# A six-stage decoder on eight cores: constants' transfers moved among ring chunks, the causal mask added on VectorE, context keys prepared earlier, recurrent halves in banks of their own

### What is the reference?

```python
x = _layernorm(x + self_attention(x))                 # 16 heads of 128, causal
x = _layernorm(x + context_attention(x, ctx))         # 16 query heads, 4 key groups, RMS-normed q and k
x = _layernorm(x + recurrent_attention(x))            # 16 heads of 16, causal, factors per column
x = _layernorm(x + differential_attention(x))         # 32 maps of 8
x = _layernorm(x + cross_attention(x, ctx))           # 16 heads of 128
x = _layernorm(x + mixture_of_experts(x))             # 32 experts, top 8
# self_attention, per head
scores = jnp.einsum('bqhe,bkhe->bhqk', q, k) / ATTN_SCALE
scores = jnp.where(causal, scores, IGNORE)
attn = jax.nn.softmax(scores, axis=-1)
# context keys
k = _rmsnorm((encoder_hidden_states @ Wk + bk).reshape(...), kn_w)
```

### What was edited?

Four parts. (1) The constants for later stages are issued behind ring chunks 9, 10, 11, 12, 14, 17 and 18, not ahead of chunk 8. (2) In the first stage the mask is no longer a bf16 matmul into the score bank: VectorE adds it to the scores, writes the negated result to SBUF and takes the minimum in the same instruction; ScalarE's exponential reads that with scale -1, and the score bank comes free at the maximum. (3) Gain, root and scaling of the context keys and their transposes and copy are done in the first stage's tail. (4) In the recurrent stage each half of queries and keys gets its own bank and signal, the value projection comes behind the first scores, and the waits are per half. Ten filler matmuls in the differential stage go.

```diff
-                pe.wait_ge(exp_ready, 2 * h)
-            pe.matmul(score[:, 0:3 * P], st.identb, st.mask[:, 0:3 * P], start=True, stop=False)
-            pe.matmul(score[:, rows[0]], qT[s][:, tile_cols(0)], kT[s][:, tile_cols(0)], start=False, stop=False)
-            pe.matmul(score[:, rows[1]], qT[s][:, tile_cols(1)], kT[s][:, :], start=False,
+                pe.wait_ge(max_ready, 2 * h)
+            pe.matmul(score[:, rows[0]], qT[s][:, tile_cols(0)], kT[s][:, tile_cols(0)], start=True, stop=True)
+            pe.matmul(score[:, rows[1]], qT[s][:, tile_cols(1)], kT[s][:, :], start=True,
                       stop=True).then_inc(scored, 1)
...
-            act.wait_ge(max_ready, TILES * (h + 1))
-            if h >= 2:
-                act.wait_ge(turned, h - 1)
             for t in range(TILES):
-                act.activation(probs[s][:, rows[t]], score[:, rows[t]], ACT.Exp, bias=negmax[s][:, t:t + 1],
-                               accum_out=rowsum[s][:, t:t + 1]).then_inc(exp_ready, 1)
+                act.wait_ge(max_ready, TILES * h + t + 1)
+                act.activation(probs[s][:, rows[t]], probs[s][:, rows[t]], ACT.Exp, bias=negmax[s][:, t:t + 1],
+                               scale=-1.0, accum_out=rowsum[s][:, t:t + 1]).then_inc(exp_ready, 1)
...
             dve.wait_ge(scored, h + 1)
+            if h >= 2:
+                dve.wait_ge(turned, h - 1)
             for t in range(TILES):
-                dve.tensor_reduce(negmax[h % 2][:, t:t + 1], score[:, rows[t]], X_AXIS, ALU.max,
-                                  negate=True).then_inc(max_ready, 1)
+                dve.tensor_tensor_reduce(probs[h % 2][:, rows[t]], score[:, rows[t]], st.mask[:, rows[t]], -1.0,
+                                         LARGEST, ALU.add, ALU.min, negmax[h % 2][:, t:t + 1]).then_inc(max_ready, 1)
...
+        st.normalise_context_keys(dve)      # self_attention, vector: before the norm
         n.vector(dve)
...
+        st.root_context_keys(pool)          # self_attention, gpsimd: before the norm
         n.gpsimd(pool)
...
         fold_values(pe, 2)                  # context_attention, tensor
+        turn_keys(pe, k, kturn, k_normed, k_turned)
         fold_values(pe, 3)
...
             if i == 0:
-                turn_keys(pe, k, kturn, k_normed, k_turned)
                 pe.wait_ge(kT_ready, 1)
...
-        for r, bank in enumerate((qbank, kbank)):      # recurrent_attention, tensor
-            for s in range(2):
+        for s in range(2):
+            for r in range(2):
                 for c in range(DC):
-                    last = pe.matmul(bank[:, s * TOK:(s + 1) * TOK], wqk[:, r, c, tile_cols(s)], st.xT[:, c, :],
+                    last = pe.matmul(qkbank[s][:, r * TOK:(r + 1) * TOK], wqk[:, r, c, tile_cols(s)], st.xT[:, c, :],
                                      start=c == 0, stop=c == DC - 1)
             last.then_inc(projected, 1)
...
-        pe.wait_ge(k_ready, 2)
         for p in range(PAIRS + 3):
             if p < PAIRS:
+                if p % (PAIRS // 2) == 0:
+                    pe.wait_ge(k_ready, p // (PAIRS // 2) + 1)
                 scores(p)
-            if p == 1:
+            if p == 0:
+                project_values()
+            if p == 2:
                 pe.wait_ge(values_act, 1)
                 pe.wait_ge(values_dve, 1)
...
-        pe.wait_ge(exp_ready, 2)            # differential_attention, tensor
-        keep_busy(pe, st, b[2], 8)
-        pe.wait_ge(diff_ready, 1)
-        keep_busy(pe, st, b[2], 2)
...
-                sp.dma_start(st.ctxT[:], d["ctxT"]).then_inc(st.ctx_loaded, 16)
-                sp.dma_start(st.ca_bk, d["ca_bk"].partition_broadcast(P)).then_inc(st.ca_loaded, 16)
-                sp.dma_start(st.ca_bq, d["ca_bq"].partition_broadcast(P)).then_inc(st.ca_loaded, 16)
...
                 for c in range(SLOTS, len(ring.chunks)):
                     ring.fetch(sp, c)
+                    if c == 9:
+                        sp.dma_start(st.ctxT[:], d["ctxT"]).then_inc(st.ctx_loaded, 16)
+                    if c == 10:
+                        sp.dma_start(st.ca_bk, d["ca_bk"].partition_broadcast(P)).then_inc(st.ca_loaded, 16)
...
+                    if c == 14:
+                        sp.dma_start(st.ca_bq, d["ca_bq"].partition_broadcast(P)).then_inc(st.ca_loaded, 16)
...
+                    if c == 18:
+                        sp.dma_start(st.da_bo[:], d["da_bo"].partition_broadcast(P)).then_inc(st.late_loaded, 16)
+                        sp.dma_start(st.router[:], d["ex_router"]).then_inc(st.late_loaded, 16)
+                        sp.dma_start(st.spread_bits[:], d["ex_spread"]).then_inc(st.late_loaded, 16)
```

More of the change, by code:

```diff
@@ L677, in square_context_keys, with normalise_context_keys, root_context_keys @@
         dve.tensor_scalar(kms[0:KEYS, :], kss[0:KEYS, :], 1.0 / HD, RMS_EPS, ALU.mult, ALU.add).then_inc(k_mean, 1)
+    def normalise_context_keys(dve):
+        dve.memset(kT[:, :, KEYS:P], 0.0)
+        dve.scalar_tensor_tensor(gain, norms[:, 0:1], ATT_SCALE, norms[:, 1:2], ALU.mult,
+                                 ALU.mult).then_inc(consts_ready, 1)
+        dve.wait_ge(k_rms, 1)
+        dve.tensor_tensor(by_group(k), by_group(k), over(krms[0:KEYS, :], HD), ALU.mult).then_inc(k_normed, 1)
+    def root_context_keys(pool):
+        pool.wait_ge(k_mean, 1)
+        pool.tensor_tensor(krms[0:KEYS, :], kms[0:KEYS, :], st.minus_half[0:KEYS, 0:KV], ALU.pow).then_inc(k_rms, 1)
+    st.normalise_context_keys, st.root_context_keys = normalise_context_keys, root_context_keys
     st.project_context_keys = lambda pe: project_context(pe, "ca_wk", kbank)
@@ L830, in scalar @@
                            ACT.Copy).then_inc(vw_ready, 1)
+            if g == 2:
+                act.wait_ge(consts_ready, 1)
+                act.wait_ge(k_turned, 1)
+                act.activation(kT[:, :, 0:KEYS], kturn[:, 0:KV * KEYS].rearrange("p (g k) -> p g k", g=KV), ACT.Copy,
+                               scale=gain).then_inc(kT_ready, 1)
         before.scalar(act, xs[:, 0, :, :])
@@ L835, in scalar @@
                 keep_qT(i)
[L836 to L840, removed]
             if i >= 2:
@@ L887, in vector @@
         keep_q(0)
[L888 to L892, removed]
         for m in range(EARLY_QUADS, QUADS):
@@ L907, in gpsimd @@
     def gpsimd(pool):
-        pool.wait_ge(k_mean, 1)
-        pool.tensor_tensor(krms[0:KEYS, :], kms[0:KEYS, :], st.minus_half[0:KEYS, 0:KV], ALU.pow).then_inc(k_rms, 1)
         for i in range(UNITS):
@@ L932, in recurrent_attention @@
     a.restart()
-    qbank, kbank, vbank = b[0], b[1], b[2:4]
+    qkbank, vbank = b[0:2], b[2:4]
     score, turn, ybank = b[4:6], (b[6], b[3]), (b[7], b[2])
@@ L982, in tensor, with project_values @@
         wqk = ring.weights("ra_wqk", 0, 2, DC, DM)
-        for r, bank in enumerate((qbank, kbank)):
-            for s in range(2):
+        for s in range(2):
+            for r in range(2):
                 for c in range(DC):
-                    last = pe.matmul(bank[:, s * TOK:(s + 1) * TOK], wqk[:, r, c, tile_cols(s)], st.xT[:, c, :],
+                    last = pe.matmul(qkbank[s][:, r * TOK:(r + 1) * TOK], wqk[:, r, c, tile_cols(s)], st.xT[:, c, :],
                                      start=c == 0, stop=c == DC - 1)
             last.then_inc(projected, 1)
-        pe.wait_ge(*ring.arrival("ra_wvo", 0))
-        wvo = ring.weights("ra_wvo", 0, 2, DC, DM)
[L991 to L995, removed]
+        def project_values():
+            pe.wait_ge(*ring.arrival("ra_wvo", 0))
+            for t in range(TILES):
+                for c in range(DC):
+                    last = pe.matmul(vbank[t][:, 0:DM], st.xT[:, c, tile_cols(t)], wvo[:, 0, c, :],
+                                     start=c == 0, stop=c == DC - 1)
+            last.then_inc(projected, 1)
+        wvo = ring.weights("ra_wvo", 0, 2, DC, DM)
         def scores(p):
@@ L1052, in scalar, with keep_values @@
         act.wait_ge(factors_ready, 1)
-        act.wait_ge(projected, 2)
         for s in range(2):
-            act.activation(cross[:, s, 0:P], kbank[:, s * TOK + P:(s + 1) * TOK], ACT.Copy,
-                           scale=factors[:, 1, s:s + 1])
-            act.activation(cross[:, s, P:3 * P], qbank[:, s * TOK:(s + 1) * TOK], ACT.Copy,
+            act.wait_ge(projected, s + 1)
+            act.activation(cross[:, s, 0:P], qkbank[s][:, TOK + P:2 * TOK], ACT.Copy, scale=factors[:, 1, s:s + 1])
+            act.activation(cross[:, s, P:3 * P], qkbank[s][:, 0:TOK], ACT.Copy,
                            scale=factors[:, 3, s:s + 1]).then_inc(crossed, 1)
[L1059 to L1064, removed]
+        def keep_values():
+            act.wait_ge(projected, 3)
+            act.wait_ge(cleared, 1)
+            for s in range(2):
+                for odd in range(2):
+                    last = act.activation(window(0, s, odd), window_source(0, s, odd), ACT.Copy)
+            last.then_inc(values_act, 1)
         def exps(p):
```

(43 more changed lines are left out.)

### What did one profiled run look like?

How to read it: one execution, slowest core, us unless ns; L and a number is a source line. 1 busy time by engine, 2 the same in 40 slices (tenths; PEclk the granted TensorE clock), 3 DMA queues, 4 the chain that set the end, 5 groups by cost and what they waited for, 6 DMA issues and landing times.

```text
span 277.7 us, 4242 instructions; the slowest of 8 cores (268.1 to 277.7 us)
## 1 busy us (share of the span) xinstructions
PE 246.1 (89%) x1508; PEld 190.5 (69%) x1508; DVE 147.3 (53%) x387; ACT 110.6 (40%) x387; POOL 74.1 (27%) x52
## 2 busy tenths in 40 slices
PE   8889959999999997899788697969988798899993
PEld 4569949999995745788527465536747436699992
DVE  0487157566657655766551895358594233531132
ACT  2435324635452425888723386230241251301100
POOL 1176235553606334222121000056034200000000
PEclk9999978999999999999999999997999999999999
DMA  5998995433322400670013100285099379400000
GB/s 125 330 272 203 257 362 208 122 107 90 136 78 76 152 2 1 205 288 1 0 30 132 69 0 2 76 217 199 4 296 352 145 257 346 192 2 0 4 0 19
DMA packets 11205, 37.19 MB, mean 134 GB/s; under 512 B 2000, under 2 KB 2896, under 8 KB 11056
## 3 DMA queue, kind: packets, MB, share of 16 engines
q1 hardware_dynamic: 11184, 36.92, 41.2%
HBM read 36.78 MB, written 0.13 MB: 133 GB/s over the span
## 4 chain that ended last, share of the span: by engine, by line
PE 52%; issue 18%; DVE 10%; SPq 8%; ACT 5%; DMA 5%; POOL 2%; POOLq 0%; ACTq 0%; DVEq 0%
PE bank L391 5%; DMA ring<-in_sa_qk 5%; PE bank L448 4%; PE bank L721 4%; PE bank L1356 3%; PE bank L1194 2%; PE bank L437 2%; PE bank L737 2%; PE bank L400 2%; PE bank L754 2%; PE bank L1220 2%; PE bank L417 2%; SPq L1854 2%; SPq L116 2%; PE bank L1375 2%
## 5 line engine op out<-in xcount | busy, mean ns | idle before, releaser
L200 POOL TENSOR_TENSOR split<-ring,split 128x1024 fp32r<-128x1024 f32 x18 | 42.7, 2371 | 51.6 <-DVE split L195 51.6
L291 POOL TENSOR_TENSOR rstd<-vareps,minus_half 128x1 f32<-128x1 f32 x8 | 4.5, 568 | 101.9 <-DVE vareps L272 101.9
L391 PE MATMUL bank<-xs,split 128*128 128x256 f32 x168 | 25.4, 302 | 1.1 <-issue 1.1
L391 PEld LDWEIGHTS bank<-xs,split 128*128 128x128 f32 x168 | 22.5, 195 | 2.3 <-issue 1.5
L512 ACT ACTIVATE area_a<-bank,area_a 128x128 f32<-128x128 f32 (+1 forms) x32 | 13.2, 416 | 25.6 <-DVE area_a L547 25.6
L448 PE MATMUL bank<-split,sa_zs 128*128 128x256 f32 x96 | 15.2, 296 | 3.2 <-DVE sa_zs L567 3.2
L448 PEld LDWEIGHTS bank<-split,sa_zs 128*128 128x128 f32 x96 | 13.4, 199 | 6.1 <-DVE sa_zs L567 4.1
L195 DVE CAST split<-ring 128x1024 fp32r<-128x1024 f32 x18 | 13.3, 737 | 8.1 <-DMA ring<-in_sa_qk 8.1
L519 ACT ACTIVATE area_a<-bank 128x384 f32<-128x384 f32 x16 | 7.8, 490 | 17.9 <-PE bank L426 17.9
L1738 DVE TENSOR_TENSOR area_c<-area_c,bank 128x512 f32<-128x512 f32 x6 | 4.1, 689 | 20.1 <-PE bank L1663 20.1
L914 POOL TENSOR_TENSOR area_b<-area_b,minus_half 128x4 f32<-128x4 f32 x8 | 8.1, 1011 | 23.0 <-DVE area_b L862 23.0
(11 more groups left out here) (230 smaller groups left out, 571.7 us busy)
## 6 DMA issues: line engine op xcount, KB each, us to landing
area_a<-in_ex_w SPq DMA_DIRECT2D x1, 5376.0 KB, 18.6
ring<-in_fa_wqo SPq DMA_DIRECT2D x8, 512.0 KB, 6.1
area_b<-in_ex_w SPq DMA_DIRECT2D x1, 3840.0 KB, 17.0
ring<-in_sa_qk SPq DMA_DIRECT2D x7, 512.0 KB, 13.4
ring<-in_sa_wv SPq DMA_DIRECT2D x4, 512.0 KB, 13.5
ring<-in_sa_wo SPq DMA_DIRECT2D x4, 512.0 KB, 12.4
ring<-in_ca_wq SPq DMA_DIRECT2D x4, 512.0 KB, 3.5
ring<-in_ca_wo SPq DMA_DIRECT2D x4, 512.0 KB, 3.3
```

Of the source, the lines that this page charges most:

```text
L200: pool.tensor_tensor(self.slots[s][:, 1, :], self.ring.weights(name, index, SLOT), self.slots[s][:, 0, :], ALU.subtract).then_inc(self.lo_ ...
L391: last = pe.matmul(dst, w[:, k, s, r, c, :], xs[:, m, c, :], start=first, stop=end)
```

### What were the times without the change?

| | |
|---|---|
| time, median of 3 runs | 279.39 us (277.0 to 280.96) |
| profiled execution: its own time | 279.73 us |
| its span, slowest core (1) | 277.7 us |
| spans of the eight cores | 268.1 to 277.7 us |
| granted clock, mean of a core | 0.978 to 0.999 |
| TensorE busy in the span | 246.1 us (89%) |
| VectorE, ScalarE, GpSimd busy | 147.3, 110.6, 74.1 us |
| mean DMA rate | 134 GB/s |

### What happened to the run time?

The kernel now needs 4.7% less time.

The changed kernel takes 265.7 and 266.2 us; the ratio to the kernel before is 0.953 (95% interval 0.946 to 0.960), that is 4.7% or about 13 us less.

What follows compares the result with a forecast made beforehand. TensorE was taken to bound the first stage, stalled by a ring chunk queued behind twelve constants. Terms 5.8 + 1.6 + 1.2 + 1.7 + 1.1 = 11.4 us lead from 279.4 to 268.0, stated as 268.5; range 264 to 274 us.

Steps and rivals of the forecast that it cites:

- Both losses at chunk 8: First stage: TensorE's 2.78 us idle and the following half-clock head go once constants are spread among later chunks; 5.8 us.
- The mask, 1.6 us: First stage: dropping the mask's matmul saves 2.6 us over 16 heads, 1.6 counted because the work moves into VectorE's maximum.
- The rival: First stage: VectorE's add-and-minimum twice as long, 9.6 us more, sets the pace; time stays 277 us; within 2% had 0.15.
- 1.2, 1.7 and 1.1 us for context, recurrent and differential stage: Later stages: context keys' wait gone 1.2, value projection filling recurrent stop 1.7, differential fillers removed 1.1 us.
- their term: Differential stage: ten filler matmuls took 2.33 us; removing them gives about 1.1, as the last product comes from VectorE.

Runs made afterwards that it cites:

- the later parts alone: Kernel before plus only context keys in the first stage's tail, recurrent halves in own banks, ten differential fillers gone; one usable execution, 273.3 us, no ratio.

### Why was the prediction right or wrong?

**The measured outcome and its cause.** The kernel became 4.7% faster (0.946 to 0.960), about 13 us, where 11.4 us were forecast. The main cause that an experiment shows is the order of the transfers: with only the constants put back ahead of ring chunk 8 the changed kernel is at 0.983 (0.974 to 0.992), so they carry 3.0 of the 4.7 points, about 8 us. The rest is a shorter head in the first stage and shorter context, recurrent and differential stages; what these are worth with everything else in place was not measured. Over all eight cores the mean span falls by 10.3 us: 3.3 from the constants, 2.3 from the mask, 1.4, 2.1 and 1.1 from the context, recurrent and differential stages, each read in one trace of a kernel with that part alone. They add up to 10.2, closer than single traces can promise (0.6 us). The slowest core gains 3.2 us more, because the cores came closer together.

**"Both losses at chunk 8 should go, 5.8 us."** The mechanism is right. VectorE waited in its fixed order 3.2 to 7.8 us for that chunk on seven cores. Behind it TensorE stood up to 3.99 us, and on two cores (1 and 3) it then ran at about half clock. With the constants moved no core waits for that chunk, and core 1, from which the 5.8 us were read, ends the first stage 6.0 us earlier (91.5 against 97.5). The Trainium skill, "TensorE: Matmul & The Clock Gate", section "HAM oscillation — how this bites in real kernels", says that waits for a DMA can throttle TensorE, so that the next work starts at half speed; the trace agrees (clock 0.67 between 34 and 44 us on the slowest core, 0.50 between 39 and 42).

**The step that failed is adding that term as the slowest core's gain.** The 5.8 us were read on one core and put into the time of the kernel. With the constants moved alone the kernel gained 0.65% or 1.8 us; with everything else done, 3.0% or about 8 us. The time is the maximum over eight cores, and there are several places where a core can fall behind. One is chunk 8 in the first stage. A second is a stop in the differential stage, before the key/value matmuls of the later cross-attention. When the constants alone were moved, cores 1 and 4 stood there 2.08 and 2.99 us, with the clock falling to 0.73 and 0.79 and the stage 3 to 4 us longer. A third is the start of the recurrent stage, where the clock fell on some cores and cost 1.7 us. Moving the constants alone left the slowest core 4.8 us above the mean, against 4.3 in the kernel before; in the changed kernel it is 1.2. There the stop in the differential stage is 0.6 to 1.6 us and no clock falls behind it. That this stop is what held back the constants alone is read from the two slowest cores of one trace; filling it was not tried. Why it came out short in the changed kernel is open: with the later parts alone it was up to 2.3 us, and in the changed kernel with the constants put back 3.79 us on one core.

**The term that the sum lacked.** The slowest core of the kernel before (core 1) had this second stop too, 2.70 us long with the clock falling behind it, and it is the dip in the 28th slice of the page from which the prediction was made. The prediction gives it nothing. Put the slowest cores before and after side by side: the first stage gains 6.2 us where 5.8 + 1.6 = 7.4 were forecast, the context stage 1.2, the recurrent 1.9, and the differential 4.1 where 1.1 was forecast (43.6 against 39.5).

**The mask, 1.6 us.** Mis-sized for the mean, where it is 2.3 us: the head went from 3.93 to 3.78 us. The forecast took a discount because VectorE's round per head was called nearly as long as TensorE's. It was not needed: VectorE's instructions of one head take about 3.0 us of the 3.93, the add with a minimum takes 355 ns where the reduction took 351, and the exponential of the first tile now starts before the second maximum ends (43.29 against 43.59 us on core 5). The rival, a VectorE instruction twice as long and a time of 277 us, fell with that number. On the time, the mask moved alone showed nothing (0.998, interval 0.992 to 1.003). The slowest cores still waited for chunk 8, so what TensorE gains ahead of that wait is lost in it; in the one trace their first stage ended 1.1 us earlier.

**The later stages.** The forecast of 1.2, 1.7 and 1.1 us for context, recurrent and differential stage met means of 1.4, 2.1 and 1.1, in one trace of the kernel with these parts alone. The 1.1 is in part luck: without the stops and clock falls, which the fillers do not touch, the differential stage shrinks from 38.9 to 38.4 us, so the ten fillers were worth about 0.5 and their term was twice too large. The clock did not fall where they had stood, and the sum still waits for VectorE's products, as forecast. The cross-attention and the experts only shifted: 15.9 and 38.1 to 38.2 us in every kernel.

**So the total was close in part by luck**: the sum is nearly that of the mean core (11.4 against 10.3), and the 3 us of narrowed spread, which it did not contain, brought the measured 13.

### What carries over to other kernels?

Where each core may wait at several places for a transfer, read every stop and every fall of the clock on every core before a term goes into the sum: a part's worth in the slowest core depends on whether the other stops are still there, and testing parts one at a time can show almost nothing for what is worth 3% when it comes last. In a queue that serves in order, bulk that is needed late stands behind the chunks that are needed next; in an engine that works in order, one late chunk holds work that does not need it. A filler in front of a sum whose last operand comes from another engine can be taken out when the clock holds without it, but it is worth less than its own length: here about 0.5 of 2.33 us.

### What did the runs show of the hardware?

- The same program's cores differ. VectorE could take up chunk 8 between 32.4 and 38.0 us on the seven waiting cores of one execution of the kernel before. The Trainium skill, "DMA: Bandwidth & Descriptors", section "Bandwidth", says that two cores streaming from one HBM domain share its bandwidth, about half each; no run here isolates that. Core 3 moved 350 GB/s between 34 and 40 us.
- The length of a stop does not alone decide whether the clock falls. At the differential stage's key/value matmuls it fell after 2.08 us (constants moved alone, core 1) and stayed at 1.00 through 2.71 us (changed kernel with the constants back, core 4).
- Nor do equal waits on two cores lead to the same clock. Ahead of the recurrent stage's first matmuls three cores of the kernel with the constants moved alone had the same idle times (0.28, 1.01 and 0.31 us); the clock fell on cores 1 and 7 and stayed at 1.00 on core 5, and the sixteen matmuls took 5.41 us on core 1 and 3.72 on core 5.
- A combined add and minimum on VectorE, with PSUM scores, a bf16 mask and an f32 result, took 0.42 us for 128 x 256 (changed kernel, core 5), with 0.08 us more for reading the accumulator, which overlaps the next instruction.
